# A fused layer on eight cores: free binding of PSUM banks, Silu on ScalarE in two batches, one batch's attention in two tiles, another load order, fewer dummy matmuls

**Trace summary.** One profiled execution on the slowest core, in us unless ns is written; L12 is line 12 of the kernel. 1 busy time (PEld: TensorE's weight loads), 2 busy tenths in 40 slices (PEclk: granted clock), 3 DMA queues, 4 the chain that ended last, 5 costly groups with the idle time before them and its releaser, 6 DMA issues.

```text
span 159.5 us, 3625 instructions; the slowest of 8 cores (155.4 to 159.5 us)
## 1 busy us (share of the span) xinstructions
PE 137.3 (86%) x1306; PEld 97.4 (61%) x1306; DVE 103.9 (65%) x342; ACT 97.3 (61%) x251; POOL 60.8 (38%) x104
## 2 busy tenths in 40 slices
PE   7537899999999999999999999999877778688740
PEld 2236799976856897877879676656653445253310
DVE  0102606338316626269946999998859999999991
ACT  4206627599565674767798898426694425688402
POOL 2324900093500355722266223622624434608222
PEclk9965568799999999999999999999999999999995
DMA  4989980000000000000000000000000000000001
GB/s 107 216 162 276 347 345 4 0 6 0 4 0 4 2 0 4 0 0 6 0 4 0 0 6 0 4 2 0 4 0 0 4 0 2 0 0 2 33 33 66
DMA packets 2565, 6.55 MB, mean 41 GB/s; under 512 B 290, under 2 KB 1442, under 8 KB 2420
## 3 DMA queue, kind: packets, MB, share of 16 engines
q1 hardware_dynamic: 2548, 6.33, 13.9%
HBM read 5.81 MB, written 0.52 MB: 40 GB/s over the span
## 4 chain that ended last, share of the span: by engine, by line
PE 51%; DVE 28%; issue 5%; ACT 5%; DMA 5%; POOL 2%; SPq 1%; POOLq 0%; DVEq 0%; ACTq 0%
PE pM L1673 7%; PE pP L1557 5%; DMA P<-in_wb 5%; PE pP L1558 5%; PE pP L1559 5%; DVE fa L1167 3%; DVE u L1215 3%; PE pDEC L1663 3%; DVE qi L1231 2%; DVE st_c L1069 2%; PE pA L1686 2%; PE pDEC L1661 2%; DVE hm L1189 2%; DVE ML L1038 1%; PE pY L1699 1%
## 5 line engine op out<-in xcount | busy, mean ns | idle before, releaser
L1539 PE MATMUL pC<-warm_src 128*128 128x512 bf16 x82 | 22.3, 416 | 1.7 <-DVE warm_src L939 0.9
L624 ACT ACTIVATE P<-pP 128x512 f32<-128x512 f32 x32 | 18.6, 598 | 8.3 <-PE pP L1559 8.0
L1557 PE MATMUL pP<-xn_hi,G_hi 128*128 128x256 f32 x64 | 20.7, 323 | 0.4 <-ACT P L624 0.4
L1558 PE MATMUL pP<-xn_lo,G_hi 128*128 128x256 f32 x64 | 18.7, 292 | 0.0
L1559 PE MATMUL pP<-xn_hi,G_lo 128*128 128x256 f32 x64 | 18.5, 290 | 0.0
L1673 PE MATMUL pM<-P,xnT 128*64 128x512 f32 x64 | 17.2, 612 | 0.2
L633 ACT ACTIVATE Lm<-pDEC 128x512 f32<-128x512 f32 x16 | 9.6, 599 | 8.9 <-PE pDEC L1663 8.8
L1539 PEld LDWEIGHTS pC<-warm_src 128*128 128x128 bf16 x82 | 8.3, 105 | 10.6 <-issue 2.8
L1038 DVE TENSOR_TENSOR ML<-pM,Lm 128x512 f32<-128x512 f32 x16 | 10.9, 680 | 5.6 <-PE pM L1673 5.6
L1557 PEld LDWEIGHTS pP<-xn_hi,G_hi 128*128 128x128 f32 x64 | 13.1, 204 | 2.3 <-issue 2.2
L1558 PEld LDWEIGHTS pP<-xn_lo,G_hi 128*128 128x128 f32 x64 | 13.1, 204 | 0.0
(11 more groups left out here) (282 smaller groups left out, 373.3 us busy)
## 6 DMA issues: line engine op xcount, KB each, us to landing
later_s<-in_later SPq DMA_DIRECT2D x1, 1417.5 KB, 13.7
P<-in_wc SPq DMA_DIRECT2D x2, 512.0 KB, 8.1
P<-in_wb SPq DMA_DIRECT2D x2, 512.0 KB, 9.8
bf_s<-in_bf SPq DMA_DIRECT2D x1, 544.0 KB, 12.4
x_s<-in_x SPq DMA_DIRECT2D x4, 128.0 KB, 9.3
ctxT<-in_ctx_t SPq DMA_DIRECT2D x1, 512.0 KB, 13.9
out_x<-x_s SPq DMA_DIRECT2D x4, 128.0 KB, 1.8
wvg<-in_w_vg SPq DMA_DIRECT2D x1, 256.0 KB, 8.9
```

Of the source, the lines that this page charges most:

```text
L624: last = act.activation(P[n % 2][:, 2 * k:2 * k + 2, :], bank.t[:, :].rearrange("p (h l) -> p h l", h=2), ACT.Copy)
L1539: pe.matmul(bank.t[:, :], warm_src[:, 0:1].broadcast_to([128, 128]), warm_src[:, 0:1].broadcast_to([128, 512]), start=True, stop=True)
L1557: pe.matmul(dst, w_hi, x_hi, start=True, stop=False)
L1558: pe.matmul(dst, w_hi, x_lo, start=False, stop=False)
```

**Starting point.**

| what | value |
| --- | --- |
| time, median of 3 runs | 161.48 us (160.19 to 161.79) |
| time of the profiled execution | 161.26 us |
| its span on the slowest core (core 1) | 159.5 us; the others 155.4 to 157.1 us |
| TensorE busy | 137.3 us (86%), 22.3 us of it dummy matmuls |
| VectorE busy | 103.9 us (65%) |
| ScalarE busy | 97.3 us (61%) |
| GpSimd busy | 60.8 us (38%) |
| chain that ended last | TensorE 51%, VectorE 28%, issue 5%, ScalarE 5%, DMA 5% |

**Computes.**

```python
# 1: gated state-space block, then a linear memory
xn = rmsnorm(x, norm_w)
proj = xn @ w_in.T                       # val, gate, B and C of 16 heads, dt
val = silu(causal_conv4(val, conv_w) + conv_b)
M = (C @ B^T) * exp(cumsum differences)  # per head, causal
out = (M @ val + D_skip * val) * silu(gate) @ w_out.T
out = out + 0.5 * (memory_scan(out, w_write, decay) @ w_read.T)
x = layernorm(2 * x + out)
# 2: cross-attention with ctx, own layer norm (g0, beta0)
x = layernorm(x + layernorm_g(softmax(mask(q @ k.T)) @ v @ Wo + bo))
# 3: quantised feed-forward
h = quant(x) @ ternary(w1).T
h = silu(depthwise_conv3(h) + b)         # 512 hidden channels
x = layernorm(x + quant(h) @ ternary(w2).T)
```

**Change tried.**

- Banks: each use is bound to any of seven banks by a list; decays and scores, which had one bank each, are spread over all. The eighth bank takes only dummy matmuls. Waits that followed from sharing a bank are now written out. The two gate products of a batch share one bank, with one Tanh and one product.
- Silu: in the feed-forward of batches 2 and 3 ScalarE computes Silu in one step, and the halved constants of the quantisation are adapted.
- Attention: batch 3 runs memory and attention as two chains of one tile, C3a and C3b.
- Loads: x of batch 0, early constants, value and gate weights, the rest of x in one transfer, and then the head weights.
- Dummies: the 70 single ones go; the 12 at the start stay, behind the first transposition.
- The last normalisation is applied on ScalarE instead of VectorE, and the lists of all engines have another order.

```diff
         bank_uses = {
-            "DEC": [("G", 0)] + [("UNIT", n, s) for n in batches for s in range(S)] + [(use, N - 1) for use in ("XQ",) + late_d],
-            "M": [("G", 1)] + [("UNIT", n, s) for n in batches for s in range(S)] + [("H3", 3)],
...
+            "A": [("XT", 0), ("G", 1), ("PAIR", 0, 2), ("M", 0, 2), ("VAL1", 1), ("GATE", 1), ("VT", 1), ("Y", 1),
+                 ("PAIR", 2, 5), ("DEC", 2, 0), ("M", 2, 2), ("PAIR", 3, 0), ("PAIR", 3, 5), ("MAX", 0), ("VT", 3), ("X1", 2),
+                 ("H2", 1), ("ACC", 3, 0), ("SC", 3, 1), ("DOWN", 1), ("H2", 3)],
...
+        idle_bank = ctx.enter_context(nc.psum_tensor("pIdle", [128, 512], F32))
...
+        C0, C1, C2 = (Chain(f"C{c}", c, range(NT), sem, C_STEPS) for c in range(last))
+        C3a, C3b = (Chain(f"C3_{t}", last, range(t, t + 1), sem, C_STEPS) for t in range(NT))
...
-            load_x(0)
+            load_x(mine(0), first_loaded)
             load(early_s[:, :], early, early_loaded)
+            load(wvg[:, :, :], w_vg, vg_loaded)
+            load_x(slice(NT, TILES), rest_loaded)
             load_heads(0)
-            load(wvg[:, :, :], w_vg, vg_loaded)
-            load_x(1)
-            load_x(2)
-            load_x(3)
             load_heads(1)
...
+            def ffn_swish(d, c):
+                if c == POOL_BLOCK:
+                    act.wait_ge(f_taps.sem, f_taps.at(d))
+                else:
+                    bank = bank_of[f"H{c}", d]
+                    act.wait_ge(bank.read, bank.number[f"H{c}", d])
+                act.wait_ge(qi_ready[c].sem, qi_ready[c].at(d - 2))
+                act.activation(u[d % 2][:, c, :], flat(fa[:, c, :, :]), ACT.Silu).then_inc(u_ready[c].sem, 1)
...
             hidden_abs(3, 3)
-            last_apply(0)
             last_apply(1)
             last_apply(2)
+            last_apply(3)
...
-            ffn_silu(2, 1)
-            ffn_silu(2, 2)
-            last_shift(0)
-            ffn_silu(2, 3)
...
             last_shift(2)
-            last_apply(3)
+            last_shift(3)
...
+            x_transposed(0)
             warm_start()
-            x_transposed(0)
+            project(0, 0)
+            x_transposed(2)
+            head_products(0)
+            project(0, 1)
...
+            memory_scores(C3a)
+            memory_values(C3a)
+            memory_values(C3b)
+            memory_scores(C3b)
+            attend(C2)
+            memory_read(C3a)
+            memory_read(C3b)
+            x1_transposed(C3a)
+            x1_transposed(C3b)
+            attention_scores(C3a)
             maxima_transposed(1)
-            attention_scores(3)
+            attention_scores(C3b)
             scales_spread(1)
-            keep_warm(9)
-            keep_warm(10)
...
```

More of the change, by code:

```diff
@@ L94, in done, with __init__, then, wait @@
         ins.then_inc(self.read, 1)
+class Chain:
+    def __init__(self, name, n, tiles, sem, steps):
+        self.n, self.tiles, self.i, self.name = n, tiles, n % 2, name
+        self.cols = slice(128 * tiles[0], 128 * tiles[-1] + 128)
+        self.key = (n,) if len(tiles) == NT else (n, tiles[0])
+        self.sem = {eng: sem(f"{name}_{eng}") for eng in steps}
+        self.at = {step: (self.sem[eng], k + 1) for eng, names in steps.items() for k, step in enumerate(names)}
+    def then(self, ins, step):
+        ins.then_inc(self.at[step][0], 1)
+    def wait(self, eng, step):
+        eng.wait_ge(*self.at[step])
+    def tile(self, t):
+        return slice(128 * (t - self.tiles[0]), 128 * (t - self.tiles[0]) + 128)
 class Steps:
@@ L258, in build @@
         late_d = ("MAX", "SCALE", "DOWN")
+        last = N - 1
+        parts = [(c,) for c in range(N - 1)] + [(N - 1, 0), (N - 1, 1)]
         bank_uses = {
[L260 to L263, removed]
@@ L276, in build @@
             banks[name] = Bank(tensor, sem(f"{name}_filled"), sem(f"{name}_read"), uses)
[L277 to L282, removed]
+            bank_of |= {use: banks[name] for use in uses}
+        idle_bank = ctx.enter_context(nc.psum_tensor("pIdle", [128, 512], F32))
+        g_bank = [bank_of["G", b] for b in range(4)]
+        first_loaded, rest_loaded = sem("first_loaded"), sem("rest_loaded")
+        x_loaded = [first_loaded] + [rest_loaded] * (N - 1)
         early_loaded, vg_loaded = sem("early_loaded"), sem("vg_loaded")
@@ L848, in _ @@
[L848 to L865 removed]
+            decay_exp(2, 1)
@@ new lines, in norm_stats, with norm_mean @@
+                    dve.wait_ge(scaled_sum.read, scaled_sum.number["O", *g.key])
+                else:
+                    g.wait(dve, "added")
+                for t in g.tiles:
+                    last = dve.bn_stats(st_c[g.i][:, t, :], src[:, t, :])
+                g.then(last, f"stats{k}")
+            def norm_mean(g, k):
+                g.wait(dve, f"stats{k}")
+                for t in g.tiles:
+                    last = dve.bn_aggr(mv_c[g.i][:, t, :], st_c[g.i][:, t, :])
+                g.then(last, f"mean{k}")
@@ new lines, in first_sum, with first_apply @@
+            def first_sum(g):
+                bank = bank_of["ACC", *g.key]
+                bank.wait(dve, ("ACC", *g.key))
+                a, b = g.tiles[0], g.tiles[-1] + 1
+                bank.done(dve.scalar_tensor_tensor(flat(r1[g.i][:, a:b, :]), flat(x_s[:, NT * g.n + a:NT * g.n + b, :]), 2.0,
+                                                   bank.t[:, 0:128 * (b - a)], ALU.mult, ALU.add))
+            def first_apply(g):
+                g.wait(dve, "rs1")
+                for t in g.tiles:
+                    last = dve.tensor_scalar(x1[g.i][:, t, :], r1[g.i][:, t, :], mv_c[g.i][:, t, 0:1], rs_c[g.i][:, t:t + 1],
+                                             ALU.subtract, ALU.mult)
+                g.then(last, "x1")
@@ new lines, in score_maximum, with weight_sum_inverse @@
+            def score_maximum(g):
+                bank = bank_of["SC", *g.key]
+                bank.wait(dve, ("SC", *g.key))
+                count = len(g.tiles)
+                g.then(dve.tensor_reduce(nmx[g.i][:, g.tiles[0]:g.tiles[-1] + 1], seqs(bank.t[:, 0:count * L]), AX.X, ALU.max,
+                                         negate=True), "nmx")
+            def weight_sum_inverse(g):
+                sums = bank_of["SC", *g.key]
+                dve.wait_ge(sums.read, sums.number["SC", *g.key])
+                own_sums = sw[g.i][:, g.tiles[0]:g.tiles[-1] + 1]
+                g.then(dve.reciprocal(own_sums, own_sums), "sw")
@@ new lines, in centred, with attention_added @@
+            def centred(g):
+                g.wait(dve, "mean2")
+                for t in g.tiles:
+                    last = dve.scalar_tensor_tensor(o[g.i][:, t, :], o[g.i][:, t, :], mv_c[g.i][:, t, 0:1], l_("g0"), ALU.subtract, ALU.mult)
+                g.then(last, "centred")
+            def attention_added(g):
+                g.wait(dve, "centred")
+                g.wait(dve, "rs2")
+                for t in g.tiles:
+                    last = dve.scalar_tensor_tensor(o[g.i][:, t, :], o[g.i][:, t, :], rs_c[g.i][:, t:t + 1], x1b[g.i][:, t, :], ALU.mult, ALU.add)
+                g.then(last, "added")
@@ new lines, in third_apply, with token_maximum @@
+            def third_apply(g):
+                g.wait(dve, "rs3")
+                if g.n >= 2:
+                    done = bank_of["DOWN", g.n - 2]
+                    dve.wait_ge(done.read, done.number["DOWN", g.n - 2])
+                for t in g.tiles:
+                    last = dve.tensor_scalar(x2[g.i][:, t, :], o[g.i][:, t, :], mv_c[g.i][:, t, 0:1], rs_c[g.i][:, t:t + 1],
+                                             ALU.subtract, ALU.mult)
+                g.then(last, "x2")
+            def token_maximum(g):
+                g.wait(dve, "x2")
+                own = slice(g.tiles[0], g.tiles[-1] + 1)
+                g.then(dve.tensor_reduce(am[g.i][:, own], x2[g.i][:, own, :], AX.X, ALU.max, apply_absolute_value=True), "am")
@@ new lines, in token_step, with token_step_inverse, token_round @@
+            def token_step(g):
+                g.wait(dve, "am")
+                own = am[g.i][:, g.tiles[0]:g.tiles[-1] + 1]
+                g.then(dve.tensor_scalar(own, own, 1e-5, 1.0 / 127.0, ALU.max, ALU.mult), "step")
+            def token_step_inverse(g):
+                g.wait(dve, "step")
+                own = slice(g.tiles[0], g.tiles[-1] + 1)
+                g.then(dve.reciprocal(qs[g.i][:, own], am[g.i][:, own]), "qs")
+            def token_round(g):
+                g.wait(dve, "qs")
+                for t in g.tiles:
+                    last = dve.tensor_scalar(xq[g.i][:, t, :], x2[g.i][:, t, :], qs[g.i][:, t:t + 1], MAGIC, ALU.mult, ALU.add)
+                g.then(last, "rounded")
@@ L1154, in xq_low, with token_rescale @@
+            def token_rescale(g):
+                g.wait(dve, "rounded")
+                for t in g.tiles:
```

(75 more changed lines are left out.)

1318 lines of the change are left out of this document (581 added, 737 removed), and 12 rows, old and new, of the table bank_uses.

**After the run.** The edit saved 4.4% of the run time.

| | before | after |
| --- | --- | --- |
| time, median of 4 runs | 161.63 us (160.19 to 163.36) | 154.0 us (153.38 to 154.49) |
| ratio, 95% interval | | 0.956 (0.946 to 0.967) |
| spans of the eight cores, profiled execution | 155.4 to 159.5 us, median 156.4 | 149.8 to 152.7 us, median 150.6 |

The change is faster by 7.6 us, or 4.4% by the ratio. Times are medians over all runs of a kernel, while each ratio leaves out slow runs (such as one more than 1.5% above the fastest of its kernel), so that it need not be the quotient of two medians. The first fence shows busy time by stretch in the changed kernel, on its slowest core (core 0), with the columns of the earlier trace rows.

What follows compares the result with a forecast made beforehand. TensorE was taken to bound the work ahead of the last stage, VectorE that from 112 us. Terms -2.5 - 2 + 1.1 + 0.3 + 0.5 + 1 gave -1.6, then -2.6 us with a shorter GpSimd wait: 158.8 us, range 152.5 to 165.0.

Steps and rivals of the forecast that it cites:

- the stated sum of -2.6 us: Whole kernel: all terms gave -1.6 us; a shorter wait for Silu on GpSimd's block, about 1 us, made it -2.6 us.
- The free binding of banks: Ahead of the last stage, TensorE-bound: useful matmuls stay the same, so binding banks freely was counted as nothing.
- The front: Kernel start: the 4.3 us head-weight wait grows some 2 us, but TensorE fills it with projections; plus 0.5 us.
- The last stage: From 112 us on, VectorE sets the pace and the change takes work from it; forecast 3.1 us shorter.
- the missing dummies: Tail without the 70 dummies: at clock 0.60, on-path matmuls cost about 2 us more, less where VectorE works: 1 us.
- 2.5 + 2 + 1 - 1.1 - 0.3: Last stage: six Silu products gone, tiles filling waits, shorter GpSimd wait; less doubled VectorE operations and scaling moved to ScalarE.
- The slower way: Middle, where TensorE binds: new order leaves gaps, clock falls, ending near 165 us; chance 0.28 for slower by over 1%.

**Why the prediction was right in its direction and wrong in its place.**

The time lies inside the predicted range (152.5 to 165.0 us) and on the predicted side, but that is mostly luck, as the mechanism was another: the predicted gain of 2.6 us was to come from the last stage, and the measured 7.6 us came mostly from ahead of it. (From 161.48 us the stated sum of -2.6 us gives 158.9 us; 158.8 was stated.)

**The main cause.** Batch 3's head values, the last TensorE products of its state-space block, end 4.9 us sooner (108.6 to 103.7 us, median of the eight cores), and the last stage behind them is only 0.9 us shorter. Two parts make up the 4.9 us. With the old loads and first steps put back into the changed kernel, and all else as changed, that end came at 106.4 us and the time was 157.7 us: so the front, the loads and first steps of all engines, is worth 2.7 us, and the order of steps behind it the other 2.2 us. The spans of all cores over more runs (156.0 us before, 153.7 us with the old front, 150.7 us changed) give 3.0 us for the front and 1.4 us for the order, so the front is the larger part.

**The free binding of banks was counted as nothing; this step failed.** The argument was that TensorE is busy for 35.97 of 36 us and its useful matmuls stay the same. But a busy engine can be busy for less long, as the price of a step depends on its neighbours. With a bank of its own for every use, two score steps (the product of C and B for one sequence, four matmuls in the trace) may follow each other directly. The second then takes 0.86 us instead of about 1.0 us, and a decay (the differences of the cumulative sum for one sequence, ten matmuls) that no longer stands ahead of a score step takes 0.55 instead of 0.65 us. With such pairs separated again in the changed kernel, five of them between the end of batch 0's head values and that of batch 3's, this stretch grew from 62.9 to 64.4 us and the time to 155.8 us. Of these 1.5 us the changes between steps are 1.0 us; the other 0.5 us is a wait for VectorE that this order brought.

Between the two kernels the pairs explain less. Counted from the start of each step to the start of the next, all score steps together take 15.1 us before and 14.0 us in the changed kernel, but all decays 9.3 and 9.7 us: 0.7 us for both, of the 1.4 to 2.2 us. The rest was not tried apart. One candidate is VectorE. In the kernel before, the chain that ended last passes from TensorE to VectorE at 91 to 95 us, ahead of batch 3's head values; in the changed kernel it stays on TensorE up to their end. So TensorE alone did not bind there before, and what the new order and the shared bank of the two gate products spare VectorE may count as well. No run shows it.

**The front was put at plus 0.5 us; this step failed in its sign.** The wait for the first head weights was to grow by some 2 us, and they come into use 2.7 us later (10.4 and 13.1 us in the median). But the second head weights come into use at nearly the same moment in both kernels (17.4 and 17.8 us), and the same loads are issued ahead of them. What the new order changes is what TensorE still has to do then. On core 5, from that moment to the end of the dt projection, it was 5.6 us before (17.06 to 20.73 + 1.96) and 4.25 us after (16.65 to 18.94 + 1.96), as a transposition, a projection and a head pair had been done in the waits.

The other share may be the clock. TensorE's granted clock between 10 and 27 us was 0.60 to 0.86 on the cores of the kernel before and is 0.90 to 1.00 now. In the changed kernel with the old front, one core with 0.90 ended its head values at 104.0 us and one with 0.60 at 108.7 us, though not by the clock alone: the second core's second weights were in use 1.8 us later. The Trainium skill, "TensorE: Matmul & The Clock Gate", section "Part 1: The HAM clock gate (the "warmup" mystery)", calls the slow level the default, which activity lifts. The trace agrees in its durations: on one core of the kernel before with more dummies in its front, the first 12 took 5.28 us, 0.44 us each, and 15 behind them 3.44 us, 0.23 us each. The granted clock of that core's first 10 us reads 1.00 all the same, so durations have to be read beside it there.

How the 2.7 to 3.0 us divide between order and clock stays open. Dummies in the waits of the kernel before, which held the clock on one core and then on four of eight, left its time at 161.0 and 160.6 us, and the median core gained nothing either. On the four cores at full clock it was 89.4 to 89.8 us from the second weights to the end of batch 3's head values, where the kernel before took 91.1 us in the median. An estimate from these rows is thus that the clock is worth some 1.6 us, if the weights come no later; but there they came into use 0.9 us later, and the slowest core waited 4.2 us for its first weights. Without its 12 dummies at the start the changed kernel took 155.0 us, 1.0 us more, and its first eight head products took 1.91 us instead of 1.06 us.

**The last stage was forecast 3.1 us shorter and is 0.9 us shorter; the missing dummies were mis-sized most.** From the end of head values to the end of the span it was 47.6 to 47.9 us before and is 46.8 to 47.0 us now. Without its 70 dummies alone, the kernel before needed 50.1 to 50.8 us, with a granted clock of 0.63 and 0.50: their absence costs 2.4 us there (medians 50.2 and 47.8), where the prediction had 1 us. If it costs as much in the changed kernel, the remaining parts, which are Silu on ScalarE, two tiles and the new order, bring 50.2 - 46.9 = 3.3 us together, where the prediction had 2.5 + 2 + 1 - 1.1 - 0.3 = 4.1 us. They were not tried one by one, so the single terms are not confirmed.

One thing that the sum left out shows in the traces. From the end of batch 3's head values on, VectorE's part of the chain that ended last fell from 30.3 us (core 1 before) to 17.9 us (core 0 after), but GpSimd's inverse roots for the normalisations rose on it from 1.2 to 7.2 us. With two tiles there are 12 of them behind that point instead of 9. What this cost was not measured apart.

**The table load was not in the sum.** Silu brings one load of 1283 ns on ScalarE, in a stretch where ScalarE is busy 19.16 of 28 us. The Trainium skill, "ScalarE: Activation LUTs", section "What ACT_TABLE_LOAD costs", gives about 1283 ns for a load, and the row has the same. The drain of about 1380 ns that it adds does not show here: ScalarE's next operation starts 0.02 us behind the load. On core 0 the load runs from 129.56 to 130.84 us, while the chain that ended last lies on VectorE, so there it was not on the path.

**The slower way did not come.** It needed a slow clock in the middle; from 60 to 96 us it is 1.00 and TensorE has no gap.

**The slowest core** gives another 1.0 us. The median core gained 5.8 us and the slowest of the profiled executions 6.8 us, as the cores now lie closer (149.8 to 152.7 us, against 155.4 to 159.5 us).

**What to carry to other kernels.**

An engine that is busy all the time still has a price per step that depends on its neighbours: look at the time from one step to the next in different orders before calling a schedule exhausted, and count buffers by which orders they allow. When an experiment slows such a stretch, look where the added time lies: of 1.5 us here, 0.5 us was another engine's wait. In a front that waits for loads, ask which work the engine can do before the late bytes land, and read on the slowest core when its loads are in use before spending effort on a clock. When a bundle moves a stage little, take one part out alone: here a loss of 2.4 us and gains of some 3.3 us stood behind 0.9 us.

**What the runs showed of the hardware that had not been expected.**

- Two score steps in a row cost TensorE less than two set apart by a decay: 5.02 against 5.53 us for the same work with two such pairs, with no idle time shown in either.
- The moment at which the same weights came into use differed between cores of one execution by up to 4.6 us (9.2 to 13.8 us for the first in the kernel before with dummies in all waits of its front). The core with the latest also ended last, at 159.8 us; the others ended at 153.1 to 157.1 us.
- From 112 us on, with the clock at 0.63 and then 0.50, the way through the last stage grew by only 2.4 us. VectorE was busy 25.61 of the 28 us up to 140 us there.
- The granted clock of the first 10 us read 1.00 while a core's first 12 dummies took 0.44 us each and the 15 behind them 0.23 us each.
